# A graph-attention layer with mixture-of-experts on one core: projections drained first, maxima for five chunks moved between the attention's batches, constant rows filled by engines

## The diff under test

Loads of all chunks are queued first. Projections, score parts and turned scores of all eight chunks run before any bound, with three PSUM banks in place of two, and the inverse deviations are taken in four lots. The folding of the experts' first weights follows. The bounds and maxima of three chunks (12 units) come next, on one pair of PSUM banks (5 and 6); those of the other five (20 units) are placed one unit every two batches inside the attention, on TensorE and on VectorE, and their splitting, turning and keeping at fixed batches. The attention's scores have three banks in place of four, the turned second input one in place of two. One packed table of constants is loaded, from which ScalarE, VectorE and GpSimd fill the constant rows. ScalarE issues the store of the turned scores.

```diff
...
+        FILL_A, FILL_V, FILL_P = (0, NB // 2), (NB // 2, NB * 3 // 4), (NB * 3 // 4, NB)
+
+        def one_hots(b, e):
+            return (ROWS[:, b * 512:e * 512].bitcast(F32).rearrange("p (b c) -> p b c", c=256),
+                    hot.unsqueeze(1).to_broadcast([P, e - b, 256]))
...
-            load(0)
-            load_turned(0)
+            for c in range(3):
+                load(c)
+                load_turned(c)
             sp.dma_start(adji, adj).then_inc(ld_adj, 16)
-            load(1)
-            load_turned(1)
-            load_turned(2)
+            for c in range(3, NCH):
+                load(c)
+                load_turned(c)
...
-            sp.wait_ge(hot_cast, 1)
-            sp.wait_ge(zeroed, 4)
-            hot = onehot[R_HOT:R_HOT + HOTS, :].unsqueeze(1).to_broadcast([HOTS, NB, 512])
-            sp.dma_start(ROWS[R_HOT:R_HOT + HOTS, :].rearrange("p (b c) -> p b c", c=512), hot).then_inc(hot_laid, 16)
-            for r in (R_EI, R_MAX):
-                one = onehot[r:r + PARTS, 0:P].unsqueeze(1).to_broadcast([PARTS, NB, P])
-                sp.dma_start(LX[r:r + PARTS, :].rearrange("p (b c) -> p b c", c=P), one).then_inc(hot_laid, 16)
...
-                sp.wait_ge(s_kept, c + 1)
-                sp.dma_start(ejei_dram[c], turned1[:, c % 2, :]).then_inc(ej_out[c], 16)
+                if c == 0:
+                    sp.wait_ge(filled_a, 1)
+                sp.wait_ge(filled_v, 3 + c // 4)
+                if c >= 6:
+                    sp.wait_ge(filled_p, 1)
                 sp.wait_ge(ej_out[c], 16)
...
-                    load_turned(m + 3)
+            for m in range(NCH + 4):
                 if m < NCH:
                     lay_scores(m)
-                if m >= 2:
-                    lay_maxima(m - 2)
-
+                if m >= 4:
+                    lay_maxima(m - 4)
+
+            for t, v in ((brb, br), (gammab, gamma), (betab, beta)):
+                sp.dma_start(t[:, :], v.partition_broadcast(t.shape[0])).then_inc(ld_f, 16)
+            sp.dma_start(iota[:, :], iota_c).then_inc(ld_f, 16)
...
+            pool.wait_ge(ld_k, 16)
+            rows, ones_at = one_hots(*FILL_P)
+            copy(rows, ones_at).then_inc(filled_p, 1)
+
+            def inverse_std(first, last):
...
-            for m in range(NCH + 2):
-                if m < NCH:
-                    inverse_std(m)
-                if 0 <= m - 1 < NCH:
-                    score_parts(m - 1)
-                if m >= 2:
-                    max_parts(m - 2)
+            for n, (first, last) in enumerate(LOTS):
+                inverse_std(first, last)
+                if n >= 1:
+                    for c in range(*LOTS[n - 1]):
+                        score_parts(c)
+            for c in range(*LOTS[-1]):
+                score_parts(c)
+            for c in range(EARLY):
+                max_parts(c)
...
             for g in range(GROUPS):
                 second_norm(g)
+                if g % 2 == 0 and EARLY + g // 2 < NCH:
+                    max_parts(EARLY + g // 2)
...
-            nc.vector.memset(ROWS[:, NB * 128:NB * 256].bitcast(U32), 0).then_inc(zeroed, 1)
-            nc.vector.memset(LX[:, :].bitcast(U32), 0).then_inc(zeroed, 1)
...
             def stats(c):
                 dve.wait_ge(ld_x[c], 16)
-                wait(dve, a_rstd, c - 1)
-                for k in range(CH):
-                    nc.vector.bn_stats(st1[:, c % 2, 6 * k:6 * k + 6], batches(X, c * CH + k)).then_inc(a_st, 1)
-
-            def maxima(c):
-                for u in range(c * CH // 2, (c + 1) * CH // 2):
-                    dve.wait_ge(t_ps, u + 1)
-                    bank = 3 + 2 * (u % 2)
-                    nc.vector.tensor_reduce(mx[:, u * 2 * HEADS:(u + 1) * 2 * HEADS],
-                                            PS[:, bank:bank + 2, :].rearrange("p a (h j) -> p (a h) j", j=P),
-                                            AX.X, ALU.max).then_inc(t_mx, 1)
+                for b in range(c * CH, (c + 1) * CH):
+                    nc.vector.bn_stats(st1[:, 6 * b:6 * b + 6], batches(X, b)).then_inc(a_st, 1)
+
+            def maxima(u):
+                dve.wait_ge(t_ps, u + 1)
+                nc.vector.tensor_reduce(mx[:, u * 2 * HEADS:(u + 1) * 2 * HEADS],
+                                        PS[:, 5:7, :].rearrange("p a (h j) -> p (a h) j", j=P),
+                                        AX.X, ALU.max).then_inc(t_mx, 1)
...
+            def fill(b, e):
+                rows, ones_at = one_hots(b, e)
+                nc.vector.tensor_copy(rows, ones_at).then_inc(filled_v, 1)
+
+            def fill_columns(b, e):
+                nc.vector.tensor_copy(LX[:, b * P:e * P].bitcast(F32), lx_col.to_broadcast([P, (e - b) * P // 2])
+                                      ).then_inc(filled_v, 1)
+
+            stats(1)
+            fill(FILL_V[0], FILL_V[0] + CH)
+            stats(2)
+            fill(FILL_V[0] + CH, FILL_V[1])
+            stats(3)
+            fill_columns(0, NB // 2)
+            stats(4)
+            fill_columns(NB // 2, NB)
+            for c in range(5, NCH):
+                stats(c)
+            for u in range(EARLY * CH // 2):
+                maxima(u)
...
             for g in range(GROUPS + 3):
-                if g < GROUPS:
-                    share(2 * g)
-                if 0 <= g - 1 < GROUPS:
-                    first_layer_out(g - 1)
-                if g < GROUPS:
-                    share(2 * g + 1)
-                if 0 <= g - 1 < GROUPS:
-                    second_stats(g - 1)
+                for half in range(2):
+                    if g < GROUPS:
+                        share(2 * g + half)
+                    if 0 <= g - 1 < GROUPS:
+                        (first_layer_out, second_stats)[half](g - 1)
+                    u = EARLY * CH // 2 + 2 * g + half
+                    if u < NB // 2:
+                        maxima(u)
...
+            act.dma_start(cst[:, :], consts_c).then_inc(ld_k, 16)
+            act.dma_start(abc, gat_a.rearrange("h d -> (h d)").partition_broadcast(P)).then_inc(ld_w, 16)
             nc.scalar.preload_act_table(ACT.Exp)
-            act.wait_ge(nh_set, 1)
-            nc.scalar.activation(ROWS[:, 0:NB * 128].bitcast(F32), neg_half[:, 0:1].to_broadcast([P, NB * 64]),
-                                 ACT.Relu).then_inc(zeroed, 1)
+            act.wait_ge(ld_k, 16)
+            rows, ones_at = one_hots(*FILL_A)
+            nc.scalar.activation(rows, ones_at, ACT.Identity).then_inc(filled_a, 1)
...
+                act.wait_ge(s_kept, c + 1)
+                act.dma_start(ejei_dram[c], turned1[:, c % 2, :]).then_inc(ej_out[c], 16)
...
-            for m in range(NCH + 3):
+            for m in range(NCH + 1):
                 if m < NCH:
                     keep_projection(m)
-                if m in FOLD_AT:
-                    keep_fold(FOLD_AT.index(m))
-                if 0 <= m - 1 < NCH:
+                if m >= 1:
                     keep_scores(m - 1)
-                if m >= 3:
-                    keep_maxima(m - 3)
+            for i in range(5):
+                keep_fold(i)
+            for c in range(EARLY):
+                keep_maxima(c)
...
+                if b % CH == 1 and 2 * CH <= b < (NCH - EARLY + 2) * CH:
+                    keep_maxima(EARLY + b // CH - 2)
+                if b % GRP == 3 and 0 <= (b - 15) // GRP < GROUPS:
+                    keep_z((b - 15) // GRP)
...
-                    wait(pe, a_kept, 2 * (u - 1))
+                    wait(pe, a_kept, 2 * (u - 2))
                     for k in range(2):
-                        last = nc.tensor.matmul(PS[:, u % 2, k * HEADS * PC:(k + 1) * HEADS * PC],
+                        last = nc.tensor.matmul(PS[:, u % 3, k * HEADS * PC:(k + 1) * HEADS * PC],
...
+
+            def bounds(u):
+
+                if u % (CH // 2) == 0:
+                    pe.wait_ge(rows_ej[2 * u // CH], 16)
+                    pe.wait_ge(rows_ei[2 * u // CH], 16)
+                if u == 0:
+                    pe.wait_ge(consts, 2)
+                wait(pe, t_mx, u)
+                for k in range(2):
+                    nc.tensor.matmul(PS[:, 5 + k, :], identb, mask4[:, :], start=True, stop=False)
+                    last = nc.tensor.matmul(PS[:, 5 + k, :], sel_ej,
+                                            ROWS[:, (2 * u + k) * 512:(2 * u + k + 1) * 512], start=False, stop=True)
+                last.then_inc(t_ps, 1)
...
-            for m in range(NCH + 3):
+            for m in range(NCH + 1):
                 if m < NCH:
                     project(m)
-                if m in FOLD_AT:
-                    fold(FOLD_AT.index(m))
-                if 0 <= m - 1 < NCH:
+                if m >= 1:
                     turn_scores(m - 1)
-                if 0 <= m - 2 < NCH:
-                    bounds(m - 2)
-                if m >= 3:
-                    turn_maxima(m - 3)
-
-            pe.wait_ge(t_mx, NB // 2)
+            for i in range(5):
```

(180 more changed lines are left out.)

4 lines of the change are left out of this document (removed).

## What the kernel has to compute

```python
def gnn(x, adj, W, a):                        # x: (64, 128, 128), already normalized
    Wh = einsum('bnf,hfd->bhnd', x, W)
    ei = einsum('bhnd,hd->bhn', Wh, a1)
    ej = einsum('bhnd,hd->bhn', Wh, a2)
    e = ei[:, :, :, None] + ej[:, :, None, :]
    e = where(e > 0, e, 0.2 * e)
    e = where(adj[None, None] > 0, e, -9e15)
    att = softmax(e, axis=-1)                 # each row needs its own maximum
    return elu(einsum('bhij,bhjd->bhid', att, Wh) heads side by side)

x = x + gnn(layernorm(x), adj, W, a)
x = x + ffn(layernorm(x))   # router: mean over nodes, top 2 of 8; expert FFN with gelu; layer norm
```

## Baseline

| what | value |
|---|---|
| time, median of 3 runs | 413.8 us (413.25 to 414.88) |
| the profiled execution | 414.28 us, span 412.5 us |
| busy: PE, DVE, ACT, POOL | 311.4, 234.1, 201.9, 219.7 us |
| 120 to 150 us: PE, DVE, ACT busy; granted clock | 23.49, 14.23, 5.13 us of 30.00; 0.83 |
| 200 to 230 us: PE, DVE, ACT busy; granted clock | 30.00, 19.86, 24.00 us of 30.00; 1.00 |
| loads of `X` and `xtr` | 16 of 512.0 KB; 231 and 240 GB/s in the first two slices |
| reduction of `maxima` (L456) | x32, 1221 ns each |
| eviction of a projection (L649) | x64, 372 ns for 128 columns and their scores |

### Its profile

The page is one execution under the profiler, slowest core; times in us unless marked ns, Lnnn a source line. Parts: engine busy times, 40 slices in busy tenths (PEclk is TensorE's granted clock), DMA queues, the critical chain, the costliest instruction groups (busy, mean ns, idle before and its releaser), DMA issues.

```text
span 412.5 us, 7158 instructions
## 1 busy us (share of the span) xinstructions
PE 311.4 (76%) x2107; PEld 252.6 (61%) x2108; DVE 234.1 (57%) x768; ACT 201.9 (49%) x444; POOL 219.7 (53%) x409
## 2 busy tenths in 40 slices
PE   0562553663936959999999999229999999999970
PEld 0452233233322326888888887118999999999970
DVE  7500623633414441567666667550459889888995
ACT  4132022122121117777878876135677777777720
POOL 7244146236062120366667567810667787878871
PEclk9999968866669688999999999655999999999995
DMA  6985302100000000000000200000910110101011
GB/s 231 240 195 219 116 7 64 44 32 9 14 5 17 17 8 3 1 2 3 0 2 2 103 2 0 2 1 3 388 48 25 39 40 25 51 26 51 26 52 51
DMA packets 12752, 22.31 MB, mean 54 GB/s; under 512 B 5459, under 2 KB 7835, under 8 KB 12315
## 3 DMA queue, kind: packets, MB, share of 16 engines
q1 hardware_dynamic: 12292, 21.59, 16.4%
q10 hardware_dynamic: 432, 0.39, 0.3%
HBM read 16.27 MB, written 4.82 MB: 51 GB/s over the span
## 4 chain that ended last, share of the span: by engine, by line
PE 65%; DVE 14%; POOL 11%; issue 3%; DMA 3%; ACT 2%; POOLq 0%; ACTq 0%; DVEq 0%; SPq 0%
PE PS L913 14%; PE PS L935 13%; PE PS L848 12%; DVE mx L456 7%; PE PS L758 4%; PE PS L837 4%; PE PS L830 3%; PE PS L839 3%; POOL rstd L320 3%; PE PS L789 3%; PE PS L790 2%; DMA ejei_dram<-turned 2%; PE PS L856 2%; ACT WH L649 1%; PE PS L804 1%
## 5 line engine op out<-in xcount | busy, mean ns | idle before, releaser
L456 DVE TENSOR_REDUCE mx<-PS 128x8 f32<-128x1024 f32 x32 | 38.1, 1221 | 71.6 <-PE PS L790 71.6
L913 PE MATMUL PS<-WH,ROWS 128*128 (+1 forms) x512 | 71.5, 285 | 2.0 <-ACT ROWS L723 2.0
L848 PEld LDWEIGHTS PS<-WH,prb 128*128 128x128 f32 x512 | 67.1, 192 | 9.4 <-ACT prb L691 0.3
L935 PE MATMUL PS<-ROWS,prb 128*128 x512 | 68.9, 279 | 0.0
L913 PEld LDWEIGHTS PS<-WH,ROWS 128*128 128x128 f32 x512 | 65.6, 201 | 2.5 <-issue 2.3
L848 PE MATMUL PS<-WH,prb 128*128 128x64 f32 x512 | 64.0, 269 | 0.0
L935 PEld LDWEIGHTS PS<-ROWS,prb 128*128 128x128 f32 x512 | 63.7, 196 | 0.3 <-issue 0.3
L758 PE MATMUL PS<-wc,xtr 128*128 128x136 f32 x128 | 29.5, 400 | 45.5 <-ACT WH L649 45.1
L758 PEld LDWEIGHTS PS<-wc,xtr 128*128 128x128 f32 x128 | 25.6, 287 | 48.5 <-ACT WH L649 47.1
L649 ACT ACTIVATE WH<-PS,rstd 128x136 f32<-128x136 f32 x64 | 19.6, 372 | 71.0 <-POOL rstd L320 62.2
L734 ACT ACTIVATE prb<-PS 128x512 f32<-128x512 f32 x64 | 38.2, 597 | 26.7 <-PE PS L913 26.2
(11 more groups left out here) (134 smaller groups left out, 511.8 us busy)
## 6 DMA issues: line engine op xcount, KB each, us to landing
X<-in_xp SPq DMA_DIRECT2D x8, 512.0 KB, 8.1
xtr<-in_xt SPq DMA_DIRECT2D x8, 512.0 KB, 5.6
out<-LX SPq DMA_DIRECT2D x16, 256.0 KB, 2.0
ROWS<-mix_dram SPq DMA_DIRECT2D x1, 3072.0 KB, 12.8
prb<-in_w SPq DMA_DIRECT2D x1, 1024.0 KB
ROWS<-in_w SPq DMA_DIRECT2D x1, 1024.0 KB
ROWS<-mix_dram SPq DMA_DIRECT2D x2, 512.0 KB, 4.5
ROWS<-bufs SPq DMA_DIRECT2D x1, 768.0 KB
```

The costliest lines, as they stand in the source:

```text
L456: nc.vector.tensor_reduce(mx[:, u * 2 * HEADS:(u + 1) * 2 * HEADS], PS[:, bank:bank + 2, :].rearrange("p a (h j) -> p (a h) j", j=P), AX.X ...
L848: last = nc.tensor.matmul(PS[:, 4 + b // 2 % 2, o:o + AVW], prb[:, b % 4, h * P:h * P + P], WH[:, at:at + AVW], start=True, stop=True)
L913: last = nc.tensor.matmul(PS[:, k, m * P:m * P + P], w1s[:, q, k, j, c * P:c * P + P], zt, start=True, stop=True)
L935: last = nc.tensor.matmul(o, prb[:, kk, m * P:m * P + P], W2T[:, bass.ds(e * FC * P + f * P, P)], start=f == 0, stop=f == FC - 1)
```

## Timing with the edit

The kernel became slower: 504.8 us median of four runs (499.0 to 510.4) against 414.3 us before.

What follows compares the result with a forecast made beforehand. The prediction took TensorE's wait on VectorE's order in the attention to outweigh a shorter front: 413.8 - 50 (front) + 78 (20 interleaved units) = 442 us, range 416 to 475, with chance 0.88 of slower.

Steps and rivals of the forecast that it cites:

- the 20 units placed between the batches stall on VectorE's order: Attention: each unit's bounds wait for the previous unit's maxima, which VectorE takes late; reciprocal to reduction's end 3.2 us.
- this costs 3.9 us per unit, 78 us for 20: Attention: TensorE idles about 3.0 us through VectorE's chain, then pays 0.9 for bounds; 78 us added over 20 units.
- A lower granted clock after such gaps could add to it: Attention: a slower TensorE clock after the idle gaps might add to the 78 us; no size given, not in the sum.
- the attention starts at about 102 us, a gain of 50 us: Front: the attention's first scores, at 152.4 us before, come at about 102 us after 12 units and the last maxima's turn.
- the 70 us forecast: Front: the bounds begin near 70 us, after projections, last statistics, score parts and the fold.
- The loads, forecast at 37 us: Front: 8.4 MB of loads at about 230 GB/s take 37 us and limit the projections, with ScalarE's 64 evictions.
- not 2.3: Front: with one bank pair, matmuls (0.9) and reduction (1.2) alternate, some 2.3 us per unit, 28 us for 12.
- The tail is unchanged: Tail, after the attention: no change in its time.
- the time would be 382 us if the reductions hid behind TensorE: Attention, strongest opposing case: reductions hide, only the matmuls are added, time 382 us; chance of a faster kernel 0.10.
- the 18 forecast for the matmuls alone: Attention, in the 382 us case: the bounds' matmuls add 20 x 0.9 = 18 us.

## Looking back

### Why the prediction had the direction right and the size wrong

The main cause of the slowdown, shown: VectorE took the maxima of a unit (two batches) only after `share`, which waits for the attend that TensorE has just issued, and after one step more; TensorE, with a single pair of banks for the bounds, had to wait for those maxima before the next unit's bounds. With nothing but VectorE's maxima moved ahead of the share, the kernel took 400.1 us in place of some 499.5, and was faster than before the change (414.3).

The prediction saw this loop and priced it rightly. The step that failed is TensorE's clock: the forecast priced TensorE's matmuls at full clock, but the gaps that the loop makes brought the attention down to a mean of 0.65, which cost 38 us more, and the fold and the units of the front ran at 0.50, which is some 19 of the 21 us that the front gained less than forecast (28.6 us in place of 50).

- That the 20 units placed between the batches stall on VectorE's order: right. The chain from the reciprocal to the end of the maxima was read as 3.2 us from the profile before, and measured 3.1 us (200.39 to 203.52 us in the profile after), with TensorE idle for 2.79 us.
- That this costs 3.9 us per unit, 78 us for 20: right as a price at full clock. With ten copies of the scores matmul filling the gap ahead of each unit's bounds, which kept the clock at 0.99, a unit took 7.16 us against 3.20 for two batches before, and the attention 191.2 us against 115.8: 75 us more.
- "A lower granted clock after such gaps could add to it": the term that was named and left out of the sum, and the larger of the two errors. While units were interleaved the changed kernel had a mean granted clock of 0.65. Its attention took 239.0 us in the profiled execution, 48 us more than with the gap filled; by the kernels' times the difference is 38 us (499.5 to 461.7). Matmuls of 512 columns started 0.43 us apart behind a gap of the changed kernel (203.97, 204.40), and 0.22 us apart with the maxima moved first (180.69, 180.91).
- That the attention starts at about 102 us, a gain of 50 us: too much. It started at 123.8, a gain of 28.6. The bounds began 12 us later than the 70 us forecast, near 82. The fold before them took 16 us (66 to 82 us at 0.50); at the rate that its last quarter had in the kernel before, where the clock was 1.00 (141.4 to 143.4 us), it would have taken some 8 us (an estimate: 0.91 + 1.05 us, times four). The loads, forecast at 37 us, kept the last statistics waiting until 43.30 us. The forecast gave no time for each step up to 70 us, so the rest of the 12 us cannot be divided further. A unit in the front then took 3.21 us and not 2.3, which makes 11 us for 12 units, with its matmuls 0.43 us apart.
- "The tail is unchanged": right, 144.5 against 144.3 us.
- That the time would be 382 us if the reductions hid behind TensorE: they did hide once they came first. The attention then took 132.9 us, 17.1 more than before, close to the 18 forecast for the matmuls alone, and TensorE was full (83.75 of 84 us). The time was 400.1 and not 382 mainly because the front gained some 28 and not 50 us.

The chain that ended last, with a quarter of the fold: first before (lines 804 and 805), then after (826 and 827), where the last load of `X` and the statistics behind it stand too.

```profile
141.54 0.91 PE PS L804 x2
142.45 1.05 PE PS L805 x2
```

```profile
38.72 4.57 DMA X<-in_xp
43.30 1.65 DVE st L449 x8
...
70.27 2.01 PE PS L826 x2
72.27 2.00 PE PS L827 x2
```

The 123 us lost in the attention of the profiled execution thus come apart: 17 for the units' own matmuls (what remains with the maxima first), 58 for the loop at full clock (191.2 - 132.9), 48 for the clock (239.0 - 191.2; 38 by the kernels' times). The fewer banks for the scores and the turned input are not among them: with all 32 units moved to the front the attention took 114.8 us with the same ones. That kernel, at 448.9 us, also shows what the interleaving is good for. With one pair of banks, and TensorE at half clock, a front with all 32 units is 36 us longer than the old one (188.4 to 152.4), and one with 12 of them 28.6 us shorter; the gain depends on the other 20 being hidden.

The Trainium skill, "Perfetto Trace Analysis", section "Optimization Strategy", says that one gap repeating on the engine that should be full can mean too little SBUF or PSUM for the next tile. Here the gap of 2.79 us repeated with each interleaved unit, and VectorE's new order alone took it away with the banks as they were, so that more banks were not needed. A second pair of banks for the interleaved bounds might have cut the loop as well; that was not tried.

### What to carry to other kernels

When work of two engines is put between the steps of a pipeline, follow one buffer round: who frees it, behind what in that engine's program order, and whether that waits for something the first engine has only just issued. The consumer's instruction belongs ahead of the waits on fresh results; here the place of one reduction in VectorE's order was worth 99 us (499.5 to 400.1). Price such a loop at the clock that TensorE will have with the gaps in it, which in this kernel was 0.65 on the mean, and 0.60 once the loop had settled.

### What the runs showed of the hardware

- With all 32 units in the front, TensorE stayed at 0.50, the lower of its two levels (1.2 of 2.4 GHz), for 104 us, although it was busy for 61.77 us of them: every 3.2 us it ran the bounds of a unit and then waited 1.3 us for the maxima. Nor was a gap needed: in the fold of the changed kernel TensorE was busy for 16.00 of 16 us, and the clock was 0.50 throughout.
- In the attention the mean granted clock went with the gap before each unit's bounds. With the maxima between the share and the second step the gaps were 1.7 us, the units 5.7 to 7.9 us apart, and the clock 0.85; in the changed kernel gaps of 2.8 us gave 0.65; with the gap filled by copies down to 0.7 to 0.8 us it was 0.99. The Trainium skill, "TensorE: Matmul & The Clock Gate", section "HAM oscillation — how this bites in real kernels", describes a loop whose recurring waits for DMA drop the engine to half clock, so that each turn starts slow. The trace of the changed kernel agrees, with waits for VectorE in place of DMA: from 203 to 304 us the mean was 0.60, and the matmuls behind a gap lasted 0.63 us (204.40), one later in the same turn 0.38 (208.41).
- Ten redundant matmuls in each of 20 gaps made the changed kernel 38 us faster (499.5 to 461.7 us).
